# Threshold search over 16-bit halves of the probabilities, ranks with the counts added in PSUM, and one-hot tiles handed over in halves, in a two-layer attention and expert kernel

## The chip, the cores and the metric

One core of one Trainium2 chip runs the kernel. Time is device time in microseconds (us). TensorE is PE, VectorE DVE, ScalarE ACT, GpSimd POOL, and SyncE, which issues most transfers, SP.

## What is computed

Two layers act on x (2 x 512 tokens of 128 features) with a context of 2 x 77 rows. Each adds an attention over the context and then an expert layer. The change is in the first expert layer, in which each of 8 experts chooses its own 128 of the 1,024 tokens:

```python
N = B * S
k = int(CAPACITY_FACTOR * N / E)
xf = x.reshape(N, D)
route_prob = jax.nn.softmax(xf @ Ws + bs, axis=-1).T
route_vals, routes = jax.lax.top_k(route_prob, k)
xin = xf[routes]
h = jax.nn.gelu(jnp.einsum('ekd,edf->ekf', xin, W1) + b1[:, None, :])
out = jnp.einsum('ekf,efd->ekd', h, W2) + b2[:, None, :]
out = out * route_vals[..., None]
final = jnp.zeros((N, D), dtype=x.dtype).at[routes.reshape(-1)].add(out.reshape(-1, D))
```

So N = 1,024 and k = 128. Of tokens with equal probability, top_k takes the earlier.

## The kernel before

The program is written out by engine, each with its own queue in order, and semaphores between them. Tokens lie on 128 partitions in T = 8 tiles. `link` lets an engine wait for its own last instruction, where the next one reads its result.

The probabilities `pr` lie on 128 partitions x 8 tiles x 8 experts, in float32. For each expert the kernel looks for the largest value that at least 128 tokens reach. A positive float32 orders as its bit pattern does, so the search fixes the bits from the top, three a round, in `SEARCH` = 10 rounds. In a round DVE forms the 7 candidates of each expert, the best so far or'ed with 1 to 7 at the round's place (line 1487). It compares all probabilities with all candidates, 7 x 64 = 448 elements per partition (line 1489). PE counts by multiplying with a matrix of ones, eight matmuls summed over the tiles (line 1023), into bank 7 of PSUM. DVE zeroes the candidates with fewer than `CAP` = 128 (line 1509) and takes the maximum (line 1512). Behind the compare of each round, DVE does one piece of other work. In round 0 it is the copy `k1T` for the second layer, in rounds 2 to 9 a part of the split of the normalised x into three bf16 parts, `zp`, which ACT shares (lines 1502 and 1506).

PE also runs matmuls on ones whose results nobody reads (`keep_clock`, line 822): `KEEP["search"]` of them after the count of each round except the second, and `KEEP["ranks"]` after the ranks. They are called fillers here.

After the search two masks are written: `ge[:, 0]` for probabilities above the threshold and `ge[:, 1]` for those equal to it (lines 1514 and 1515). PE finds for every token how many marked tokens stand at or before it, for both masks at once: a triangular matrix within the tile (line 1035) and ones for the earlier tiles (line 1038). It counts the first mask (line 1042). DVE derives how many equal ones are still needed (`need`, line 1519), and from that the slot from 1 to 128 of each token at each expert, or 0 (lines 1521 to 1526). POOL meanwhile splits `pr` into three bf16 parts (`prp`, lines 546 to 548) for the gather.

From the slots DVE builds 64 one-hot tiles `S` of 128 x 128, one for each token tile and expert (line 1530), and signals after each eight. With them PE gathers the tokens of all experts (line 1061, six matmuls of 512 columns for each token tile) and their probabilities (line 1065), and turns the tiles for the way back (line 1054). The experts' matmuls and the second layer follow.

The first constants come from POOL (lines 442 to 491), between its waits for statistics: the triangular matrix `tri16`, the slot numbers, the digits of the search.

## Time and profile before

| | |
|---|---|
| three runs | 247.15, 247.80 and 248.56 us, median 247.8 |
| the profiled execution, in all | 246.77 us |
| its span, first to last instruction | 245.0 us |
| PE busy | 224.4 us, 1,616 matmuls |
| DVE busy | 179.5 us, 549 instructions |
| ACT, POOL busy | 122.6 us, 110.6 us |
| DMA | 11.99 MB, on average 49 GB/s |

The span is that of one execution taken with the hardware profiler; the 1.8 us around it belong to the time but show no instruction. An engine's busy time counts what it executes, not what the program waits for: an engine can be busy all the time and bound nothing, as PE is with its fillers.

### The profile page before, as it was taken

Reading aid. Unit: us, or ns where it says so; the run is one execution under the profiler, and the core shown is the slowest. Engines: PE = TensorE matmul, PEld = TensorE weight load, DVE = VectorE, ACT = ScalarE, POOL = GpSimd, SP = SyncE. Lnnn points to the kernel's source line nnn. Section 1 sums busy time; section 2 is a strip of 40 time slices with the busy share of each in tenths; the row PEclk is TensorE's granted clock in tenths of the full one; section 3 lists DMA queues with packets and bytes.
Section 4 is the critical chain, followed back from the end, with each engine's and each line's share of the span. In section 5 each row is a group of like instructions: output and inputs, shape, how many; then the busy total and the mean of one; then the engine's idle time right before and its main releaser. Section 6 shows DMA issues by size and latency. Waiting matters only on the chain.

```text
span 245.0 us, 4527 instructions
## 1 busy us (share of the span) xinstructions
PE 224.4 (92%) x1616; PEld 169.1 (69%) x1616; DVE 179.5 (73%) x549; ACT 122.6 (50%) x235; POOL 110.6 (45%) x135
## 2 busy tenths in 40 slices
PE   7789999999998667999899988998999999999984
PEld 2655788888885323566799975666877777777752
DVE  2797988998826887990465758799799965565674
ACT  2189554744636930155835320848754565545440
POOL 6378489679941002019700025020237667767710
PEclk9999999999999999999999999999999999999998
DMA  4908280000009800000000000000000000001001
GB/s 117 329 20 282 55 345 0 1 4 0 0 3 345 341 3 0 3 0 3 1 3 0 3 0 3 0 0 3 0 3 0 0 1 3 0 0 43 3 0 43
DMA packets 5354, 11.99 MB, mean 49 GB/s; under 512 B 565, under 2 KB 4181, under 8 KB 4693
## 3 DMA queue, kind: packets, MB, share of 16 engines
q1 hardware_dynamic: 5185, 11.19, 13.3%
q10 hardware_dynamic: 148, 0.52, 0.5%
q8 instruction: 13, 0.21, 0.4%
q14 instruction: 8, 0.07, 0.1%
HBM read 11.16 MB, written 0.52 MB: 48 GB/s over the span
## 4 chain that ended last, share of the span: by engine, by line
PE 60%; DVE 25%; POOL 4%; DMA 4%; ACT 3%; issue 3%; DVEq 0%; POOLq 0%; ACTq 0%
PE ps L1202 6%; PE ps L1204 5%; PE ps L1203 5%; PE ps L1061 4%; PE ps L1257 3%; PE ps L1254 3%; PE ps L1255 3%; PE ps L1242 3%; DMA xs<-in_x_dram 3%; PE ps L975 3%; DVE cmp L1489 3%; PE ps L1082 2%; PE ps L1092 2%; PE ps L938 2%; PE ps L1102 2%
## 5 line engine op out<-in xcount | busy, mean ns | idle before, releaser
L573 POOL TENSOR_TENSOR hw_lo<-hw,hw_hi 128x512 fp32r<-128x512 f32 x28 | 35.5, 1296 | 21.7 <-ACT hw_hi L790 21.7
L809 ACT ACTIVATE sg<-ps 128x512 f32<-128x512 f32 x34 | 20.1, 596 | 31.0 <-PE ps L1204 26.4
L1712 DVE TENSOR_TENSOR hw<-region,ps 128x512 f32<-128x512 f32 x32 | 21.2, 685 | 14.6 <-PE ps L1242 12.8
L1699 DVE TENSOR_TENSOR region<-sg,ps 128x512 f32<-128x512 f32 x34 | 23.1, 681 | 2.9 <-PE ps L1204 2.6
L822 PE MATMUL ps<-ones 128*128 128x512 bf16 x83 | 22.2, 403 | 1.0 <-POOL ones L442 1.0
L465 POOL TENSOR_SCALAR veps<-mv 128x4 f32<-128x4 f32 (+3 forms) x8 | 1.9, 238 | 40.1 <-DVE mv L1317 36.3
L790 ACT ACTIVATE hw_hi<-hw 128x512 fp32r<-128x512 f32 x32 | 18.9, 624 | 1.9 <-DVE hw L1712 1.8
L975 PE MATMUL ps<-U,region 128*128 128x128 f32 x160 | 19.2, 275 | 0.2 <-ACT region L657 0.2
L524 POOL TENSOR_TENSOR region<-region,rc 128x1024 f32<-128x1024 f32 x8 | 15.4, 1920 | 8.1 <-DVE rc L1420 5.5
L975 PEld LDWEIGHTS ps<-U,region 128*128 128x128 f32 x160 | 18.7, 192 | 0.4 <-issue 0.4
L714 ACT ACTIVATE region<-ps 128x1024 bf16<-128x1024 bf16 x8 | 8.3, 1034 | 18.9 <-PE ps L1054 18.9
L1254 PE MATMUL ps<-hw_hi,dn_lo 128*128 128x512 f32 x34 | 17.2, 506 | 0.0
L657 ACT ACTIVATE region<-ps 128x512 f32<-128x512 f32 x16 | 8.7, 596 | 14.8 <-PE ps L962 14.8
L1202 PE MATMUL ps<-z_hi,gate_hi 128*128 128x512 f32 x33 | 13.9, 422 | 0.5 <-DVE xs L1579 0.5
L1257 PE MATMUL ps<-hw_lo,dn_hi 128*128 128x512 f32 x34 | 13.6, 400 | 0.8 <-DVE hw_lo L1717 0.8
L1202 PE MATMUL ps<-z_hi,up_hi 128*128 128x512 f32 x33 | 13.0, 393 | 1.1 <-DVE region L1699 1.1
L1255 PE MATMUL ps<-hw_hi,dn_hi 128*128 128x512 f32 x34 | 13.4, 394 | 0.0
L1408 DVE TENSOR_REDUCE mx<-ps 128x12 f32<-128x924 f32 (+1 forms) x16 | 12.5, 780 | 1.1 <-PE ps L942 1.0
L728 ACT ACTIVATE wk<-ps,cl 128x128 f32<-128x128 f32 x32 | 9.3, 384 | 8.0 <-PE ps L1082 8.0
L1419 DVE TENSOR_REDUCE sm<-region 128x16 f32<-128x1232 f32 x8 | 11.4, 1431 | 2.4 <-ACT region L648 2.0
L1412 DVE TENSOR_TENSOR region<-ps,mx 128x924 f32<-128x924 f32 (+1 forms) x16 | 12.8, 800 | 0.5
L822 PEld LDWEIGHTS ps<-ones 128*128 128x128 bf16 x83 | 7.6, 102 | 8.1 <-issue 1.6
(294 smaller groups left out, 579.1 us busy)
## 6 DMA issues: line engine op xcount, KB each, us to landing
w1s<-in_w_dram SPq DMA_DIRECT2D x1, 2048.0 KB, 7.8
w2s<-in_w_dram SPq DMA_DIRECT2D x1, 2048.0 KB, 12.9
dn<-in_down_dram SPq DMA_DIRECT2D x1, 1088.0 KB, 8.1
gs<-in_gate_dram SPq DMA_DIRECT2D x1, 1088.0 KB, 5.0
us<-in_up_dram SPq DMA_DIRECT2D x1, 1088.0 KB, 9.0
wk<-in_w_kv_dram SPq DMA_DIRECT2D x1, 512.0 KB, 4.8
wqT<-in_wq_t_dram SPq DMA_DIRECT2D x1, 512.0 KB, 7.9
xs<-in_x_dram ACTq DMA_DIRECT2D x1, 512.0 KB, 6.8
```

The costliest lines, as they stand in the source:

```text
L524: g.tensor_tensor(pn[:, s, 0:H * JM].rearrange("p (h j) -> p h j", h=H), pe_[:, s, :, 0:JM], rc1[:, s].unsqueeze(2).broadcast_to([P, H, JM ...
L573: g.tensor_tensor(hw_lo[:, n % 3, :], hidden(n), hw_hi[:, n % 3, :].bitcast(F32), ALU.subtract)\
L790: a.activation(hw_hi[:, n % 3, :], hidden(n), ACT.Copy).then_inc(hwhi_ready, 1)
L809: a.activation(sg[:, n % 2, :], bank(gate_bank(n)), ACT.Silu).then_inc(sg_ready, 1)
L822: mm(bank(b), ones16[:], ones16[:].unsqueeze(1).broadcast_to([P, 4, P]), start=True, stop=True)
L975: ins = mm(bank(6 + s, 0, P), pT[:, s, c, :], U[:, b, c, :], start=(c == 0), stop=(c == NC - 1))
L1202: mm(to, hi[:, w], z_hi[:, r], start=True, stop=False)
L1254: mm(bank(6), dn_lo[:, w], hw_hi[:, k, :], start=(c == 0), stop=False)
L1255: mm(bank(6), dn_hi[:, w], hw_hi[:, k, :], start=False, stop=False)
L1257: mm(bank(6), dn_hi[:, w], hw_lo[:, k, :], start=False, stop=(c == CH)).then_inc(dn_done, 1)
L1699: v.tensor_tensor(hu[:, n % NHU, :], sg[:, n % 2, :], bank(up_bank(n)), ALU.mult).then_inc(hu_ready, 1)
L1712: v.tensor_tensor(hw[:, m % NHW, :], hu[:, n % NHU, :], bank(4 + m % 2), ALU.mult).then_inc(hw_ready, 1)
```

## The change

**Search.** The probabilities' bits are shifted up by one (`bits`), and their upper 16 bits are copied out as uint16 (`high`). Five rounds search the upper halves, with uint16 candidates and digits. Before round 5 the lower half comes in: `code` is 40,000 times the distance of the upper half from the threshold found, plus half of the lower 16 bits plus one (`low`), clamped to 0 to 65,535. So a smaller upper half gives 0, a larger one 40,000 or more, and an equal one its lower half. Five more rounds search `code`. Round 5 uses candidates that POOL made ahead. `cand`, `digits` and `best` are uint16 all through. The fillers per round go from 4 to 3.

**Ranks.** `after16` holds minus one where a token stands after another in its tile, `minus16` minus one everywhere. PE adds to the rank of equal ones the count of the first mask over all tiles, and gives for the first mask the negative count of those after. DVE then compares with `CAP` itself, without `need`, and with two instructions fewer. The masks are signalled apart, and PE starts with the first. The fillers after the ranks go from 14 to 9.

**Handing over.** `S_ready` is signalled after every four tiles, and PE waits for each half ahead of its three matmuls.

The diff, without the line that names the type:

```diff
@@ -29,7 +30,8 @@
 E0, F0 = 8, 512
 FC = F0 // P
 CAP = N // E0
-SEARCH = 10
+SEARCH, HALF = 10, 5
+FIRST_LO, ABOVE = 1, 40000
 NM = 7
 
 E1, I1 = 32, 64
@@ -44,7 +46,7 @@
 CATCH_UP = 14
 CUT = 8
 
-KEEP = {"start": 8, "context": 2, "softmax": 8, "search": 4, "ranks": 14, "probs": 2, "norm3": 10, "zhi": 3}
+KEEP = {"start": 8, "context": 2, "softmax": 8, "search": 3, "ranks": 9, "probs": 2, "norm3": 10, "zhi": 3}
 NHU, NHW = LEAD + 3, 3
 EPS = 1e-5
 
@@ -85,10 +87,12 @@
         ones16 = sb("ones16", [P, P], BF16)
         ones_row = sb("ones_row", [1, P])
         tri16 = sb("tri16", [P, P], BF16)
+        after16 = sb("after16", [P, P], BF16)
+        minus16 = sb("minus16", [P, P], BF16)
         slot_no = sb("slot_no", [P, P], BF16)
         pair_sel = sb("pair_sel", [2, P])
         digit_i = sb("digit_i", [P, NM], I32)
-        digits = sb("digits", [P, SEARCH, NM], I32)
+        digits = sb("digits", [P, HALF, NM], U16)
         esel = sb("esel", [3 * E1, CH * P], BF16)
         earlier = sb("earlier", [P, NG, NG])
         scan_keep = sb("scan_keep", [P, TB, E1])
@@ -140,11 +144,16 @@
         prp = sb("prp", [P, T, E0, 3], BF16)
         zr = wqT
         zp = sb("zp", [P, 3, T, P], BF16)
-        cand = sb("cand", [P, NM, E0], I32)
-        best = sb("best", [P, 2, NM + 1, E0])
+        cand = sb("cand", [P, 2, NM, E0], U16)
+        best = sb("best", [P, 3, NM + 1, E0], U16)
+        bits = sb("bits", [P, T, E0], I32)
+        halves = bits[:].rearrange("p t e -> p (t e)").bitcast(U16).rearrange("p (t e w) -> p t e w", t=T, w=2)
+        high = sb("high", [P, T, E0], U16)
+        low = sb("low", [P, T, E0])
+        above = sb("above", [P, T, E0])
+        code = sb("code", [P, T, E0], U16)
         cmp = sb("cmp", [P, NM, T, E0], BF16)
         ge = sb("ge", [P, 2, T, E0], BF16)
-        need = sb("need", [P, E0])
         ceq = sb("ceq", [P, T, E0])
         q1 = sb("q1", [P, T, E0])
         q2 = sb("q2", [P, T, E0])
@@ -477,6 +486,10 @@
             link(g.memset(tri16[:], 1.0))
             g.affine_select(out=tri16[:], in_=tri16[:], compare_op=ALU.is_ge, fill=0.0, base=0,
                             pattern=[[1, P]], channel_multiplier=-1)
+            link(g.memset(after16[:], 0.0))
+            g.affine_select(out=after16[:], in_=after16[:], compare_op=ALU.is_ge, fill=-1.0, base=0,
+                            pattern=[[1, P]], channel_multiplier=-1)
+            g.memset(minus16[:], -1.0)
             g.iota(slot_no[:], [[1, P]], base=1, channel_multiplier=0, allow_small_or_imprecise_dtypes=True)
             g.iota(digit_i[:], [[1, NM]], base=1, channel_multiplier=0)
             link(g.memset(earlier[:], 1.0))
@@ -486,9 +499,13 @@
             g.memset(scan_keep[:, :, 0:1], 0.0)
             pool.wait_ge(ln_stats, 1)
             first_rstd(TB, T).then_inc(ln_rstd, 1)
-            for k in range(SEARCH):
-                g.tensor_scalar(digits[:, k, :], digit_i[:], float(1 << 3 * (SEARCH - 1 - k)), None, ALU.mult)
-            g.memset(best[:], 0.0).then_inc(moe_consts_ready, 1)
+            for k in range(HALF):
+                ins = g.tensor_scalar(digits[:, k, :], digit_i[:], float(1 << 3 * (HALF - 1 - k)), None, ALU.mult)
+            link(ins)
+            g.tensor_scalar(cand[:, 1], digits[:, 0, :].unsqueeze(2).broadcast_to([P, NM, E0]), float(FIRST_LO), None,
+                            ALU.add)
+            g.memset(best[:, 2], float(FIRST_LO))
+            g.memset(best[:, 0:2], 0.0).then_inc(moe_consts_ready, 1)
 
             def low_parts(b):
 
@@ -540,7 +557,7 @@
             ln(T - 1, T, 4).then_inc(ln_rstd, 1)
 
 
-            pool.wait_ge(ge_ready, 1)
+            pool.wait_ge(ge_ready, 2)
             for part in range(2):
                 src = pr[:] if part == 0 else prr[:, 0]
                 link(g.tensor_copy(prp[:, :, :, part], src))
@@ -548,7 +565,7 @@
             g.tensor_copy(prp[:, :, :, 2], prr[:, 0]).then_inc(prp_ready, 1)
 
 
-            pool.wait_ge(S_ready, T)
+            pool.wait_ge(S_ready, 2 * T)
             for j, (whole, hi, lo) in enumerate(((gs, gate_hi, gate_lo), (us, up_hi, up_lo))):
                 pool.wait_ge(split_hi, j + 1)
                 for q in range(CUT):
@@ -1032,14 +1049,19 @@
 
             pe.wait_ge(ge_ready, 1)
             rank = bank(6, 0, 2 * T * E0).rearrange("p (g t e) -> p g t e", g=2, t=T)
-            mm(rank, tri16[:], ge[:], start=True, stop=False, skip_group_check=True)
+            above, ties = rank[:, 0], rank[:, 1]
+            mm(above, after16[:], ge[:, 0], start=True, stop=False, skip_group_check=True)
+            for k in range(T):
+                every = ge[:, 0, k, :].unsqueeze(1)
+                mm(ties, ones16[:], every.broadcast_to([P, T, E0]), start=False, stop=False, skip_group_check=True)
+                if k > 0:
+                    mm(above[:, 0:k, :], minus16[:], every.broadcast_to([P, k, E0]), start=False, stop=(k == T - 1),
+                       skip_group_check=True)
+            pe.wait_ge(ge_ready, 2)
+            ins = mm(ties, tri16[:], ge[:, 1], start=False, stop=False, skip_group_check=True)
             for k in range(T - 1):
-                for w in range(2):
-                    mm(rank[:, w, k + 1:T, :], ones16[:],
-                       ge[:, w, k, :].unsqueeze(1).broadcast_to([P, T - 1 - k, E0]),
-                       start=False, stop=(k == T - 2), skip_group_check=True)
-            for t in range(T):
-                ins = mm(bank(7, 64, E0), ones16[:], ge[:, 0, t, :], start=(t == 0), stop=(t == T - 1))
+                ins = mm(ties[:, k + 1:T, :], ones16[:], ge[:, 1, k, :].unsqueeze(1).broadcast_to([P, T - 1 - k, E0]),
+                         start=False, stop=(k == T - 2), skip_group_check=True)
             ins.then_inc(rank_done, 1)
             keep_clock(KEEP["ranks"], 3)
 
@@ -1055,8 +1077,8 @@
                 ins.then_inc(st_done, 1)
 
             for t in range(T):
-                pe.wait_ge(S_ready, t + 1)
                 for half in range(2):
+                    pe.wait_ge(S_ready, 2 * t + half + 1)
                     for part in range(3):
                         ins = mm(bank(half), zp[:, part, t, :],
                                  S[:, t, 4 * half:4 * half + 4, :].rearrange("p e s -> p (e s)"),
@@ -1482,16 +1504,27 @@
             v.tensor_tensor(pr[:], lg[:], bt(sm8[:, 2, :]), ALU.mult).then_inc(pr_ready, 1)
             dve.wait_ge(pr_ready, 1)
 
+            link(v.tensor_scalar(bits[:], pr[:].bitcast(I32), 1, None, ALU.logical_shift_left))
+            link(v.tensor_copy(high[:], halves[:, :, :, 1]))
+
             for k in range(SEARCH):
-                cur, nxt = best[:, k % 2], best[:, (k + 1) % 2]
-                link(v.tensor_tensor(cand[:], cur[:, 0, :].bitcast(I32).unsqueeze(1).broadcast_to([P, NM, E0]),
-                                     digits[:, k, :].unsqueeze(2).broadcast_to([P, NM, E0]), ALU.bitwise_or))
-                v.tensor_tensor(cmp[:], pr[:].unsqueeze(1).broadcast_to([P, NM, T, E0]),
-                                cand[:].bitcast(F32).unsqueeze(2).broadcast_to([P, NM, T, E0]), ALU.is_ge)\
-                 .then_inc(cmp_ready, 1)
+                cur, nxt, cnd = best[:, 2 if k == HALF else k % 2], best[:, (k + 1) % 2], cand[:, int(k == HALF)]
+                if k == HALF:
+                    thr = best[:, k % 2, 0, :].unsqueeze(1).broadcast_to([P, T, E0])
+                    link(v.tensor_tensor(above[:], high[:], thr, ALU.subtract))
+                    link(v.scalar_tensor_tensor(out=above[:], in0=above[:], scalar=float(ABOVE), in1=low[:], op0=ALU.mult,
+                                                op1=ALU.add))
+                    link(v.tensor_scalar(code[:], above[:], 0.0, 65535.0, ALU.max, ALU.min))
+                else:
+                    link(v.tensor_tensor(cnd, cur[:, 0, :].unsqueeze(1).broadcast_to([P, NM, E0]),
+                                         digits[:, k % HALF, :].unsqueeze(2).broadcast_to([P, NM, E0]), ALU.add))
+                half = high if k < HALF else code
+                v.tensor_tensor(cmp[:], half[:].unsqueeze(1).broadcast_to([P, NM, T, E0]),
+                                cnd.unsqueeze(2).broadcast_to([P, NM, T, E0]), ALU.is_ge).then_inc(cmp_ready, 1)
                 if k == 0:
                     dve.wait_ge(l1k_done, 1)
                     v.tensor_scalar(k1T[:], bank(3, 0, BJ), cl[:, 5:6], None, ALU.add).then_inc(l1k_ready, 1)
+                    v.tensor_scalar(low[:], halves[:, :, :, 0], 0.5, float(FIRST_LO), ALU.mult, ALU.add)
                 if k == 1:
                     dve.wait_ge(l1v_done, 1)
                     v.tensor_tensor(v1[:], bank(4, 0, 2 * P, J).rearrange("p (b d) -> p b d", b=B),
@@ -1508,27 +1541,25 @@
                 dve.wait_ge(cnt_done, k + 1)
                 link(v.scalar_tensor_tensor(out=cur[:, 1:NM + 1, :],
                                             in0=bank(7, 0, NM * E0).rearrange("p (m e) -> p m e", m=NM),
-                                            scalar=float(CAP), in1=cand[:].bitcast(F32), op0=ALU.is_ge, op1=ALU.mult))
+                                            scalar=float(CAP), in1=cnd, op0=ALU.is_ge, op1=ALU.mult))
                 link(v.tensor_reduce(nxt[:, 0, :], cur.rearrange("p m e -> p e m"), X, ALU.max))
             thr = best[:, SEARCH % 2, 0, :].unsqueeze(1).broadcast_to([P, T, E0])
-            v.tensor_tensor(ge[:, 0], pr[:], thr, ALU.is_gt)
-            v.tensor_tensor(ge[:, 1], pr[:], thr, ALU.is_equal).then_inc(ge_ready, 1)
+            v.tensor_tensor(ge[:, 0], code[:], thr, ALU.is_gt).then_inc(ge_ready, 1)
+            v.tensor_tensor(ge[:, 1], code[:], thr, ALU.is_equal).then_inc(ge_ready, 1)
             dve.wait_ge(rank_done, 1)
-            dve.wait_ge(ge_ready, 1)
+            dve.wait_ge(ge_ready, 2)
             rank = bank(6, 0, 2 * T * E0).rearrange("p (g t e) -> p g t e", g=2, t=T)
-            link(v.tensor_scalar(need[:], bank(7, 64, E0), -1.0, float(CAP), ALU.mult, ALU.add))
-            nb = need[:].unsqueeze(1).broadcast_to([P, T, E0])
-            v.tensor_tensor(q1[:], rank[:, 1], nb, ALU.is_le)
-            link(v.tensor_tensor(ceq[:], rank[:, 1], nb, ALU.min))
-            v.tensor_tensor(q2[:], q1[:], ge[:, 1], ALU.mult)
+            v.scalar_tensor_tensor(out=q1[:], in0=rank[:, 1], scalar=float(CAP), in1=ge[:, 1], op0=ALU.is_le, op1=ALU.mult)
+            link(v.tensor_scalar(ceq[:], rank[:, 1], float(CAP), None, ALU.min))
+            v.tensor_tensor(q2[:], q1[:], ge[:, 0], ALU.add)
             link(v.tensor_tensor(ceq[:], rank[:, 0], ceq[:], ALU.add))
-            link(v.tensor_tensor(q2[:], q2[:], ge[:, 0], ALU.add))
             link(v.tensor_tensor(slot[:], q2[:], ceq[:], ALU.mult))
 
             for t in range(T):
                 for e in range(E0):
                     ins = v.tensor_scalar(S[:, t, e, :], slot_no[:], slot[:, t, e:e + 1], None, ALU.is_equal)
-                ins.then_inc(S_ready, 1)
+                    if e % 4 == 3:
+                        ins.then_inc(S_ready, 1)
             dve.wait_ge(l1m_done, 1)
             v.tensor_copy(c1[:], bank(5, 256, BJ))
             v.tensor_copy(M1[:], bank(5, 0, BJ)).then_inc(l1m_ready, 1)
```

In the order of the instructions, three places. The first is DVE between rounds 4 and 5 of the search. `best` is the threshold so far, `cmp` the comparison; before:

```order
L1512 TENSOR_REDUCE best<-best 128x8 [waits dve_step]
L1487 TENSOR_TENSOR cand<-best,digits 128x56 [waits dve_step]
L1489 TENSOR_TENSOR cmp<-pr,cand 128x448 [waits dve_step]
L1502 TENSOR_TENSOR wqT<-z,zp 128x256 [waits zp_hi]
L1509 SCALAR_TENSOR_TENSOR best<-ps,cand 128x56 [waits cnt_done]
L1512 TENSOR_REDUCE best<-best 128x8 [waits dve_step]
```

and with the change:

```order
L1545 TENSOR_REDUCE best<-best 128x8 [waits dve_step]
L1514 TENSOR_TENSOR above<-high,best 128x64 [waits dve_step]
L1515 SCALAR_TENSOR_TENSOR above<-above,low 128x64 [waits dve_step]
L1517 TENSOR_SCALAR code<-above 128x64 [waits dve_step]
L1522 TENSOR_TENSOR cmp<-code,cand 128x448 [waits dve_step]
L1535 TENSOR_TENSOR wqT<-z,zp 128x256 [waits zp_hi]
L1542 SCALAR_TENSOR_TENSOR best<-ps,cand 128x56 [waits cnt_done]
L1545 TENSOR_REDUCE best<-best 128x8 [waits dve_step]
```

Three instructions, each waited for, stand where the candidates were formed; the compare reads `code`.

The second is PE behind the last filler of the search (`ge` are the masks), before:

```order
L1035 MATMUL ps<-ge,tri 128x128 [waits ge_ready]
L1038 MATMUL ps<-ge,ones 128x56 x2
L1038 MATMUL ps<-ge,ones 128x48 x2
L1038 MATMUL ps<-ge,ones 128x40 x2
L1038 MATMUL ps<-ge,ones 128x32 x2
L1038 MATMUL ps<-ge,ones 128x24 x2
L1038 MATMUL ps<-ge,ones 128x16 x2
L1038 MATMUL ps<-ge,ones 128x8 x2
L1042 MATMUL ps<-ge,ones 128x8 x8
L822 MATMUL ps<-ones 128x512 x14
L1061 MATMUL ps<-region,zp 128x512 [waits ident16_ready,S_ready,prp_ready,zp_ready]
L1061 MATMUL ps<-region,zp 128x512 x5
```

and now, from the last of the 16 matmuls that need only the first mask (line 1053 once, 1056 eight times, 1058 seven times) to the first of the gather:

```order
L1058 MATMUL ps<-ge,minus 128x56
L1061 MATMUL ps<-ge,tri 128x64 [waits ge_ready]
L1063 MATMUL ps<-ge,ones 128x56
L1063 MATMUL ps<-ge,ones 128x48
L1063 MATMUL ps<-ge,ones 128x40
L1063 MATMUL ps<-ge,ones 128x32
L1063 MATMUL ps<-ge,ones 128x24
L1063 MATMUL ps<-ge,ones 128x16
L1063 MATMUL ps<-ge,ones 128x8
L839 MATMUL ps<-ones 128x512 x9
L1083 MATMUL ps<-region,zp 128x512 [waits ident16_ready,S_ready,prp_ready,zp_ready]
```

The wait for the second mask stands at line 1061, with 8 matmuls behind 16.

The third is DVE from the masks to the first one-hot tile (`region` holds the tiles), before:

```order
L1514 TENSOR_TENSOR ge<-pr,best 128x64 [waits dve_step]
L1515 TENSOR_TENSOR ge<-pr,best 128x64
L1519 TENSOR_SCALAR need<-ps 128x8 [waits ge_ready,rank_done]
L1521 TENSOR_TENSOR q<-ps,need 128x64 [waits dve_step]
L1522 TENSOR_TENSOR ceq<-ps,need 128x64
L1523 TENSOR_TENSOR q<-q,ge 128x64 [waits dve_step]
L1524 TENSOR_TENSOR ceq<-ps,ceq 128x64
L1525 TENSOR_TENSOR q<-q,ge 128x64 [waits dve_step]
L1526 TENSOR_TENSOR slot<-q,ceq 128x64 [waits dve_step]
L1530 TENSOR_SCALAR region<-slot_no,slot 128x128 [waits dve_step]
```

and now:

```order
L1547 TENSOR_TENSOR ge<-code,best 128x64 [waits dve_step]
L1548 TENSOR_TENSOR ge<-code,best 128x64
L1552 SCALAR_TENSOR_TENSOR q<-ps,ge 128x64 [waits ge_ready,rank_done]
L1553 TENSOR_SCALAR ceq<-ps 128x64
L1554 TENSOR_TENSOR q<-q,ge 128x64 [waits dve_step]
L1555 TENSOR_TENSOR ceq<-ps,ceq 128x64
L1556 TENSOR_TENSOR slot<-q,ceq 128x64 [waits dve_step]
L1560 TENSOR_SCALAR region<-slot_no,slot 128x128 [waits dve_step]
```

The 8-element instruction and one of 64 elements are gone between the ranks and the tiles.

## Rows read from the trace of the kernel before

**Rows 1.** The page: span, and the chain of waits by engine.
```profile
span 245.0 us, 4527 instructions
...
PE 60%; DVE 25%; POOL 4%; DMA 4%; ACT 3%; issue 3%; DVEq 0%; POOLq 0%; ACTq 0%
```

**Rows 2.** Busy time by stretch: search, its second round, gather; columns in the first line.
```profile
core 0: us, PE busy (x) PEld busy (x) DVE busy (x) ACT busy (x) POOL busy (x), PEclk, DMA share, GB/s
76.96:96.01 19.05, 12.32 (x122) 5.39 (x120) 16.59 (x50) 10.63 (x20) 0.00 (x0) 1.00 0.40 170
79.10:81.00 1.90, 1.02 (x13) 0.76 (x12) 1.66 (x5) 1.84 (x6) 0.00 (x0) 1.00 1.05 448
100.24:115.10 14.86, 14.83 (x164) 9.19 (x165) 9.45 (x58) 6.15 (x6) 5.78 (x9) 1.00 0.01 2
```

**Rows 3.** Timeline (start us, length us), one round of the search, DVE and PE.
```profile
82.93 0.62 DVE L1489 TENSOR_TENSOR cmp<-pr,cand 128x448 bf16<-128x448 f32 x1
83.47 0.42 DVE L1502 TENSOR_TENSOR wqT<-z,zp 128x256 f32<-128x256 f32 x1
...
83.61 0.38 PE L1023 MATMUL ps<-cmp,ones 128*128 128x56 bf16 x8 [0.66 <-DVE cmp L1489]
...
84.03 0.22 DVE L1509 SCALAR_TENSOR_TENSOR best<-ps,cand 128x56 f32<-128x56 f32 x1
84.28 0.27 DVE L1512 TENSOR_REDUCE best<-best 128x8 f32<-128x64 f32 x1
...
84.58 0.22 DVE L1487 TENSOR_TENSOR cand<-best,digits 128x56 int32<-128x56 int32 x1
```

**Rows 4.** VectorE's groups by line and shape (xcount | busy us, mean ns).
```profile
L1489 DVE TENSOR_TENSOR cmp<-pr,cand 128x448 bf16<-128x448 f32 x10 | 6.3, 626 | 0.3
...
L1512 DVE TENSOR_REDUCE best<-best 128x8 f32<-128x64 f32 x10 | 2.7, 268 | 0.3
...
L1545 DVE TENSOR_TENSOR y<-y,region 128x128 f32<-128x128 f32 x8 | 2.3, 293 | 0.3
...
L1546 DVE CAST region<-y 128x128 bf16<-128x128 f32 x8 | 1.8, 226 | 0.3
```

**Rows 5.** Timeline of the first round of the search.
```profile
77.75 0.37 DVE L1494 TENSOR_SCALAR k1T<-ps,cl 128x154 f32<-128x154 f32 x1
```

**Rows 6.** Timeline from the last round to the first gather matmuls.
```profile
96.01 0.22 DVE L1514 TENSOR_TENSOR ge<-pr,best 128x64 bf16<-128x64 f32 x1
96.15 0.22 DVE L1515 TENSOR_TENSOR ge<-pr,best 128x64 bf16<-128x64 f32 x1
...
96.43 0.23 PE L1035 MATMUL ps<-ge,tri 128*128 128x128 bf16 x1
...
97.05 3.18 PE L822 MATMUL ps<-ones 128*128 128x512 bf16 x14
...
97.23 0.17 DVE L1519 TENSOR_SCALAR need<-ps 128x8 f32<-128x8 f32 x1 [0.86 <-PE ps L1042]
...
97.95 0.29 POOL L548 CAST prp<-prr 128x64 bf16<-128x64 f32 x1
...
98.22 0.22 DVE L1525 TENSOR_TENSOR q<-q,ge 128x64 f32<-128x64 f32 x1
98.47 0.23 DVE L1526 TENSOR_TENSOR slot<-q,ceq 128x64 f32<-128x64 f32 x1
98.73 10.50 DVE L1530 TENSOR_SCALAR region<-slot_no,slot 128x128 bf16<-128x128 bf16 x64
...
100.27 1.45 PE L1061 MATMUL ps<-region,zp 128*128 128x512 bf16 x6
```

**Rows 7.** Timeline of POOL's constants, and of the wait behind them.
```profile
13.19 0.24 POOL L477 MEMSET tri<- 128x128 bf16 x1
13.50 0.36 POOL L478 TENSOR_SCALAR_AFFINE_SELECT tri<-tri 128x128 bf16<-128x128 bf16 x1
...
16.02 0.19 POOL L471 TENSOR_SCALAR veps<-mv 128x4 f32<-128x4 f32 x1 [0.97 <-DVE mv L1317]
```

More of the change, by code:

```diff
@@ L11 @@
 I32 = mybir.dt.int32
+U16 = mybir.dt.uint16
 F32R = mybir.dt.float32r
```

## The prediction

> **What bounds the kernel now.** I read the page's chain of waits first, then the busy time by stretch, then the timeline of the stretch that is changed. The chain gives TensorE 60% and VectorE 25% of 245.0 us [rows 1]: it passes from one engine to the other by stage, so the stage has to be looked at, not the totals. The search runs from 76.96 to 96.01, 19.05 us in ten rounds, 1.905 us each, with DVE busy 16.59 us and PE 12.32 us [rows 2]. One round is a closed loop [rows 3]: the candidates (start 84.58), 0.25 us later the compare (0.62), 0.06 us after its end PE's eight count matmuls (0.38), 0.04 us later the masked product (0.22), then the maximum (start 84.28), and 0.30 us later the next candidates. Nothing outside the loop holds it: the fifth DVE instruction of the round, the 128x256 subtraction, runs beside the count and ends at 83.89, while the product starts at 84.03. PE's fillers stand behind the count and end before the next compare does, since PE still shows 0.66 us idle. So each nanosecond off the compare is one off the round, ten times.
>
> After the search, both masks are written, PE ranks them from 96.43, DVE starts on the result at 97.23, runs seven short instructions until 98.73, and then writes 64 one-hot tiles in 10.50 us, 0.163 us from start to start [rows 6]. PE fills with 14 matmuls that begin at 97.05 and end at 100.23 (3.18 us) and starts the gather at 100.27 [rows 6]. The eighth tile ends at 98.73 + 7 x 0.163 + 0.25 = 100.12, so PE's fillers, not DVE, set that start by about 0.1 us. From there PE is busy 14.83 of 14.86 us [rows 2], while DVE needs 8 x 0.163 = 1.31 us for each eighth of the tiles and PE 1.86 us: only the first tile's wait counts.
>
> **The change, part by part.** *The compares.* They keep 448 elements, but every operand is now two bytes wide. The group costs 626 ns with four-byte inputs [rows 4]. No row has a VectorE instruction with two tensor inputs of two bytes, so the cost lies between 626 ns (nothing gained) and a halved share per element. That share comes from the rows: 448 elements take 626 ns and the masks' 64 take 0.22 us [rows 4, 6], so (626 - 220)/384 = 1.06 ns each. The nearest row that beats this is the 128x128 cast at 226 ns against 293 ns for the same size with two inputs [rows 4]: 67 ns less, which is 64 elements at 1.05, two at a time. I take the same here, since the operands' inner rows are contiguous: 626 - 224 x 1.05 = 391 ns, ten times 0.235 us, **-2.35 us**. The Trainium skill has a rule for just this case (Vector Engine (DVE) Microarchitecture Reference, section 5.1): two results per cycle where all inputs and the output are of two bytes and step by one; an estimate by it is 224 cycles of 0.96 GHz less, 0.233 us. No run here shows it yet.
>
> *The candidates* are of two bytes as well, 56 elements. If they too ran two at a time they would lose 28 x 1.05 = 29 ns in nine rounds, 0.26 us. I count nothing: one of their inputs repeats each digit eight times, which is not the contiguous reading of the compare. The same section of the Trainium skill speaks against a gain here: one element read again and again as an input of such an instruction ran at one result per cycle; by it the term is 0, by the two-byte rule alone it would be -0.26. The product reads PSUM in four bytes and the maximum, 268 ns [rows 4], reads with a stride; both keep their time in the sum.
>
> *Ahead of the first round* come a shift of 64 elements and a copy of its upper halves, each waited for. The nearest row with 64 elements is 0.22 us, and 0.25 from start to start (98.22 to 98.47) [rows 6]; a 128-element cast of 226 ns [rows 4] bounds them from above, half the mask's 0.22 from below. Two times 0.25, **+0.50 us** (0.25 to 0.56). *At the sixth round* a subtraction, a multiply-add and a clamp, 64 elements each, take the place of the candidates: 3 x 0.25 - 0.25, **+0.50 us** (0.3 to 0.6). *The lower halves* are made in the first round, behind the 0.37 us copy [rows 5]. That copy starts 0.09 us before the compare ends; with 0.3 us until the next can start and 0.22 for it, DVE is free 0.43 us after the compare, and the count lets the product go 0.48 us after it [rows 3]: nothing, by 0.05 us. If PE's count were not there it would cost 0.2.
>
> *The masks* are handed over one by one. PE can start when the first is there, 96.15 - 96.01 = 0.14 us earlier. A matmul of 512 columns takes 0.216 us of PE's time: 14 take 3.18, the gather's six 1.45, eight more 1.73 [rows 6]. Before, 23 rank and count matmuls run from 96.43 to the first filler's real start, 100.23 - 14 x 0.216 = 97.21, so 0.034 us each; now there are 24, of which 16 need only the first mask and cover the second one's 0.14 us. -0.14 + 0.03 = **-0.11 us**. POOL's split of the probabilities waits for the second mask as before; it ended at 98.24 [rows 6], 2.03 us ahead of the gather, which comes 1.2 us nearer to it.
>
> *After the ranks*, two of DVE's seven instructions go: the 8-element one (0.17, 0.20 with its wait) and one of 64 elements (0.25 from start to start), so 1.50 becomes 1.05 us. The first gather matmul needs four tiles in place of eight, 4 x 0.163 = 0.65 us less. That would be 1.10 us, from a start that the fillers held 0.1 us late. Five fillers go: 5 x 0.216 = 1.08 us. Nine end 1.94 us after the rank matmuls; four tiles are there after 0.04 + 1.05 + 3 x 0.163 + 0.25 + 0.06 = 1.89. So the fillers still set it and the gain is theirs, **-1.08 us**. The second four tiles come 0.65 us after the first, and PE's three matmuls on those take 3 x 0.216 = 0.65: no new wait, at most 0.05 us once.
>
> *POOL's constants*: a memset, a select and a memset more, 0.31 + 0.36 + 0.24 = 0.91 us, ahead of the instruction at 16.02 in front of which POOL waits 0.97 us [rows 7]: hidden. Behind it the digits are five instructions fewer and three others more. If that idle time were less, 0.1 us or so would reach the statistics of x. Removing one filler per round costs and gives nothing while PE waits for the compare.
>
> Sum: -2.35 + 0.50 + 0.50 - 0.11 - 1.08 = **-2.54 us**. The profiled execution took 246.77 us in all, which gives 244.2. It was 1.0 us quicker than the median of the three runs, 247.8, and the later runs will be medians, so I move the median by the same sum: **245.3 us**. What follows the gather is a chain through PE with all its loads long landed, and moves as a whole.
>
> **The rivals.** *The compare gains nothing* (16-bit integers in and bf16 out, or the repeated rows, keep it at one element at a time). For it: no row shows a two-input instruction do otherwise. Against: the cast does. Then the sum is -0.19 and the time 247.6; no change.
>
> *The tail's gain is eaten*: PE's first matmuls wait for the tiles, or POOL's parts come late. Against: the sums above leave 0.05 us and 0.8 us. At half the gain, 0.54 us lost, 245.9; still faster.
>
> *The clock falls*, the one that ends on the other side. One filler of four goes from each round. PE's clock reads 1.00 in every stretch [rows 2], also in the second round, where PE has no fillers and is busy 1.02 of 1.90 us, 54%. Now an ordinary round has 1.24 - 0.216 = 1.02 us of work (12.32 in ten rounds is 1.23 each) in 1.67, 61%, and the sixth 1.02 in 2.17, 47%, less than any before. If the clock fell to its lower level, 1.2 GHz, there and came back only during the fillers after the ranks, PE's times would double: five counts of 0.38, +1.9; the ranks, +0.8; nine fillers, 9 x 0.216, +1.94: 4.64 us, less the gain of 2.54, **249.9 us**. It decides the sign from 2.54 us on. Against it: the dense stretch before the search, and seven rounds at 61% where 54% was borne once.
>
> **How the numbers follow.** A measurement of this kernel tells about 0.5%, 1.24 us, from no change, so faster means below 246.6. The forecast has a chance of 0.76, the eaten tail 0.06, no gain in the compare 0.12, the clock 0.06. Faster 0.80 (the first two, a little less for the noise), same 0.14, slower 0.06. The range starts at 243.8: the sum with the candidates' 0.26 and the short ends of the added instructions (0.45 in all), from a base as low as the profiled run, 1.0 below the median. It ends at 247.3, which takes in the eaten tail, the long ends, and the part of the no-gain case in which the base lies 0.3 or more below its median; 249.9 lies outside.
>
> **What would show it.** Right: compares of 390 ns, rounds of 1.67 us, the sixth 2.17, the search from the first candidates to the first mask 17.2 us, the first gather matmul 2.7 us after the second mask's end (96.37 to 100.27, 3.90, before), the granted clock at 1.00, and the stretch behind that unchanged in length. Wrong: compares still at 626 ns, a DVE or PE wait named for the tiles between the halves, or a clock below 1.00 from the sixth round on.

## Result, and the profile after

The changed kernel takes **245.53 us** (median of 5 runs, 245.3 to 245.73) beside 247.8 for the kernel before (5 runs, 247.15 to 249.1): ratio 0.9896, 95% interval 0.9864 to 0.9929. That is 2.3 us by the medians and 1.8 to 3.4 by the interval: faster, 0.2 us above the forecast.

The page after, its first line and its chain of waits by engine:

```profile
span 243.5 us, 4505 instructions
...
PE 63%; DVE 23%; POOL 4%; ACT 3%; issue 3%; DMA 2%; SPq 0%; DVEq 0%; POOLq 0%; ACTq 0%
```

Busy time by stretch, of the search, its sixth round, and the first 15 us of the gather:

```profile
core 0: us, PE busy (x) PEld busy (x) DVE busy (x) ACT busy (x) POOL busy (x), PEclk, DMA share, GB/s
77.80:94.96 17.16, 10.19 (x111) 4.51 (x111) 14.73 (x54) 10.11 (x20) 0.00 (x0) 1.00 0.41 173
84.71:86.87 2.16, 1.03 (x11) 0.42 (x11) 1.85 (x7) 2.16 (x3) 0.00 (x0) 1.00 0.07 30
97.98:113.00 15.02, 15.02 (x167) 9.35 (x168) 10.24 (x63) 6.33 (x7) 5.33 (x8) 1.00 0.01 1
```

The second row is the sixth round with what stands ahead of its compare, from the fifth compare's start to the sixth's. The search is 1.89 us shorter than in [rows 2], at the same granted clock of 1.00. VectorE's groups in the search (xcount | busy us, mean ns | idle):

```profile
L1542 DVE SCALAR_TENSOR_TENSOR best<-ps,cand 128x56 uint16<-128x56 f32 x10 | 2.2, 217 | 1.3
L1522 DVE TENSOR_TENSOR cmp<-code,cand 128x448 bf16<-128x448 uint16 x5 | 2.0, 392 | 0.2
L1522 DVE TENSOR_TENSOR cmp<-high,cand 128x448 bf16<-128x448 uint16 x5 | 2.0, 391 | 0.2
L1519 DVE TENSOR_TENSOR cand<-best,digits 128x56 uint16<-128x56 uint16 x9 | 2.0, 217 | 0.3
```

The compare went from 626 ns [rows 4] to 391; product and candidates kept their times. The hand-over behind the search:

```profile
94.96 0.19 DVE L1547 TENSOR_TENSOR ge<-code,best 128x64 bf16<-128x64 uint16 x1
95.07 0.18 DVE L1548 TENSOR_TENSOR ge<-code,best 128x64 bf16<-128x64 uint16 x1
...
95.87 2.10 PE L839 MATMUL ps<-ones 128*128 128x512 bf16 x9
96.05 0.23 DVE L1552 SCALAR_TENSOR_TENSOR q<-ps,ge 128x64 f32<-128x64 f32 x1 [0.80 <-PE ps L1063]
...
96.44 0.41 POOL L564 TENSOR_TENSOR prr<-prr,prp 128x64 f32<-128x64 f32 x1
96.44 0.22 DVE L1554 TENSOR_TENSOR q<-q,ge 128x64 f32<-128x64 f32 x1
...
97.09 1.23 DVE L1560 TENSOR_SCALAR region<-slot_no,slot 128x128 bf16<-128x128 bf16 x7
...
97.98 0.38 PE L1083 MATMUL ps<-region,zp 128*128 128x512 bf16 x1
```

The gather starts 2.73 us after the second mask's end (3.90 before), as its fillers end. From `pr` to the gather's start it is 97.98 - 77.08 = 20.90 us, 2.67 less than the 23.57 before (76.70 to 100.27). But from there to the end it is 145.5 us and was 144.7. Some 20 us behind the gather's start, at the first expert's output `y`, stands this (timeline, first POOL, then DVE and PE):

```profile
107.67 5.79 POOL L573 TENSOR_TENSOR gate_lo<-gs,gate_hi 128x272 fp32r<-128x272 f32 x8 [10.46 <-DVE region L1560]
...
113.40 5.80 POOL L573 TENSOR_TENSOR up_lo<-us,up_hi 128x272 fp32r<-128x272 f32 x8
...
117.27 0.29 DVE L1573 TENSOR_TENSOR y<-ps,b2s 128x128 f32<-128x128 f32 x1 [4.28 <-PE ps L1114]
117.60 1.69 DVE L1574 TENSOR_SCALAR y<-y,pv 128x128 f32<-128x128 f32 x1
119.32 0.23 DVE L1575 CAST region<-y 128x128 bf16<-128x128 f32 x1
...
120.52 0.84 PE L1124 MATMUL ps<-region 128*128 128x128 bf16 x12 [1.49 <-DVE region L1578]
120.69 0.29 DVE L1574 TENSOR_SCALAR y<-y,pv 128x128 f32<-128x128 f32 x1
```

L1574 takes 0.29 us for every other expert (the last line) and **1.69** for the first. It ends at 119.29, and POOL's run of eight subtractions, which shares neither data nor a semaphore with it, at 119.20. The same place before:

```profile
115.06 5.81 POOL L556 TENSOR_TENSOR up_lo<-us,up_hi 128x272 fp32r<-128x272 f32 x8
...
119.90 0.33 DVE L1543 TENSOR_SCALAR y<-y,pv 128x128 f32<-128x128 f32 x1
120.26 0.69 DVE L1544 CAST region<-y 128x128 bf16<-128x128 f32 x1
...
121.92 0.84 PE L1102 MATMUL ps<-region 128*128 128x128 bf16 x12 [0.60 <-DVE region L1547]
```

There the multiply lost 0.04 us and the cast 0.46, and the cast ends (120.95) just behind POOL's run (120.87). So the wait was 0.50 us and is 1.40: 0.90 of the gain was given back in a place that neither the diff nor a semaphore touches. Where POOL's run stands follows from the kernel: POOL waits for the last tile (its first subtraction starts at 107.67, 0.09 us behind it) and then needs 16 subtractions, 11.5 us. Tiles handed over in fours bring PE's work forward, but not the last tile and so not POOL's run. Counted from `pr`, the first `y` comes 2.68 us earlier than before (117.27 and 119.57), the end of POOL's run only 2.05 (119.20 and 120.87). That is 0.63 of the 0.90. The other 0.27 comes with the multiply, which got in between two of POOL's subtractions before and doesn't now, so that the whole cast follows behind the run.

An account that leaves out the start: `pr` stands 64.7 to 64.8 us behind POOL's first statistics in the profiles of all variants, but these came anywhere from 11.94 (before) to 14.13 us, with the loads. From `pr` on:

```
                           before   after   difference
pr -> gather's start        23.57   20.90   -2.67
pr -> first y, PE's start   45.22   43.44   -1.78
pr -> end                  168.3   166.4    -1.9
```

### The profile page after: what moved, and what is told of

It is laid out like the page before. It is cut to its first block, busy times and chain, and to the rows that moved or that the text cites. A ratio compares the mean times of both kernels' runs of the same rounds, so it can differ in the third digit from the quotient of the medians.

```text
span 243.5 us, 4505 instructions
## 1 busy us (share of the span) xinstructions
PE 222.6 (91%) x1603; PEld 169.4 (70%) x1603; DVE 178.2 (73%) x552; ACT 122.4 (50%) x235; POOL 110.6 (45%) x135
## 4 chain that ended last, share of the span: by engine, by line
PE 63%; DVE 23%; POOL 4%; ACT 3%; issue 3%; DMA 2%; SPq 0%; DVEq 0%; POOLq 0%; ACTq 0%
PE ps L1224 6%; PE ps L1226 5%; PE ps L1225 5%; PE ps L1083 4%; PE ps L1279 3%; PE ps L1264 3%; PE ps L1276 3%; PE ps L1277 3%; PE ps L992 3%; PE ps L1104 2%; PE ps L1114 2%; PE ps L955 2%; PE ps L1124 2%; DMA wk<-in_w_kv_dram 2%; DVE sm L1441 2%
## 5 line engine op out<-in xcount | busy, mean ns | idle before, releaser
L839 PE MATMUL ps<-ones 128*128 128x512 bf16 x69 | 18.8, 401 | 1.0 <-POOL ones L451 1.0
L1276 PE MATMUL ps<-hw_hi,dn_lo 128*128 128x512 f32 x34 | 17.2, 505 | 0.0
L1226 PE MATMUL ps<-z_hi,gate_lo 128*128 128x512 f32 x33 | 12.9, 391 | 0.0
```

Of the source, the lines that this page charges most:

```text
L839: mm(bank(b), ones16[:], ones16[:].unsqueeze(1).broadcast_to([P, 4, P]), start=True, stop=True)
L1226: return mm(to, lo[:, w], z_hi[:, r], start=False, stop=True)
L1276: mm(bank(6), dn_lo[:, w], hw_hi[:, k, :], start=(c == 0), stop=False)
```

## The experiments

Each ran beside the kernel before on the same chip; its median there was 248.02 (e1 to e4), 247.66 (e5 to e8) and 248.1 (e9 to e12). "From `pr` on" is the span less the time of `pr`, from the variant's one profile. Against the kernel before, the timed differences came out 0.1 to 0.9 us larger than these (for the change 2.3 against 1.9). The figure of the kernel before rests on one profiled execution. Between variants of one of these three groups the two agree to 0.2, once to 0.5 (e4).

**The theory**: a VectorE instruction of one source waits at `y` for POOL's subtractions, and the tail's gain is lost there. **The rivals**: the loss was scatter of one execution; the multiply is slow for a reason of its own, the first use of its operand for instance; or the loss came with the masks' new order.

**e1_again**, the changed kernel once more.

> The changed kernel once more, as the base for the others on the same chip. In its profile one VectorE instruction, the first expert's 128x128 TENSOR_SCALAR at line 1574, took 1.69 us where the others take 0.29, and it ended 0.1 us after POOL's last subtraction of up_lo. If that belongs to the change, it shows here again, at 1.2 to 1.8 us, and the kernel before shows 0.7 us at most in its place. If it was chance in one profile, it is gone. Time 245.3 to 245.8 either way if before is at 247.8.

Measured 245.79 (0.9916, 0.9893 to 0.994).

```profile
96.51 0.32 POOL L564 TENSOR_TENSOR prr<-prr,prp 128x64 f32<-128x64 f32 x1
96.52 0.39 DVE L1554 TENSOR_TENSOR q<-q,ge 128x64 f32<-128x64 f32 x1
...
117.84 1.69 DVE L1574 TENSOR_SCALAR y<-y,pv 128x128 f32<-128x128 f32 x1
```

The 1.69 us is there again, and with 1.68 and 1.70 in e4 and e8 below, so it is no scatter. A second such place shows: `q<-q,ge` took 0.39 us and POOL's subtraction its usual 0.32, where in the profile after it was 0.22 and POOL 0.41. Both start within 0.01 us, and one of them pays (in e4, where VectorE starts 0.02 us ahead, it is POOL, with 0.39). The tiles then come later and PE waits 0.17 us for them.

**e2_pool_later**: the last three of POOL's eight subtractions go behind its first statistics of the next layer.

```diff
-for q in range(CUT):
+for q in range(CUT if j == 0 else CUT - 3):
...
-ins.then_inc(gate_split, 1)
+if j == 0:
+    ins.then_inc(gate_split, 1)
...
 ln(t0, t1, 5 + count).then_inc(ln_rstd, 1)
+if count == 0:
+    for q in range(CUT - 3, CUT):
+        r = slice(CHS * P // CUT * q, CHS * P // CUT * (q + 1))
+        ins = g.tensor_tensor(up_lo[:, r], us[:, r], up_hi[:, r].bitcast(F32), ALU.subtract)
+    ins.then_inc(gate_split, 1)
```

> The changed kernel, with the last three of POOL's eight subtractions for up_lo (0.72 us each) moved behind its first rstd of the second layer. Theory A, VectorE waits for POOL at a shared access to SBUF: POOL now ends at about 117.0, ahead of the first expert's VectorE work at 117.3, line 1574 takes 0.29 us in all eight places, and the time falls by 0.8 to 1.4 us against the repeated change. Theory B, that instruction is slow for another reason (first use of its operand, for instance): it still takes 1.7 us, and the time stays within 0.2 us. Risk to both: the moved work delays a wait at 142 to 152 us, up to 0.5 us.

Measured **244.74** (0.9878, 0.9851 to 0.9906), 1.05 less than e1; from `pr` on 1.03 less.

```profile
117.64 0.29 DVE L1580 TENSOR_SCALAR y<-y,pv 128x128 f32<-128x128 f32 x1
...
139.77 2.19 POOL L583 TENSOR_TENSOR up_lo<-us,up_hi 128x272 fp32r<-128x272 f32 x3
139.92 0.91 DVE L1600 SCALAR_TENSOR_TENSOR p<-ps,rstd,c 128x77 f32<-128x77 f32 x4 [1.56 <-POOL rstd L475]
140.86 0.47 DVE L1603 TENSOR_REDUCE sm<-p 128x4 f32<-128x308 f32 x1
141.37 0.92 DVE L1604 TENSOR_TENSOR p<-p,sm 128x308 f32<-128x308 f32 x1
```

The multiply is back at 0.29 us and 1.40 are won there; its operand is used here for the first time as well, so that rival is out. But 0.44 go again at the new place: `p<-p,sm`, two inputs in SBUF, takes 0.92 us instead of 0.48, and ends 0.33 behind POOL's run (142.29 and 141.96). The reduction with one input and the multiply-add out of PSUM, beside the same run, keep their times.

**e3_before_pool_later**, the same edit to the kernel before.

> The kernel before with the same three subtractions moved. Theory A: the cast at line 1544 falls from 0.69 to 0.23 us and the TENSOR_SCALAR ahead of it from 0.33 to 0.29, a gain of 0.5 us, so less than in the changed kernel, because there the experts start 0.6 us earlier against POOL. Theory B: no gain in either.

Measured 247.45 (0.9977, 0.9959 to 0.9996): 0.57 less. In its trace multiply and cast are at 0.29 and 0.23 us (0.50 won, as expected), and `p<-p,sm` at 0.92 (0.44 lost, which the expectation left out). From `pr` on only 0.13 is left, and the runs' interval, 0.1 to 1.0, holds that as well. The kernel before had little to win here; the changed one has 1 us.

**e5_fillers_14** and **e7_eight_tiles**, the tail's own two parts taken back in the changed kernel:

```diff
-KEEP = {... "ranks": 9, ...}
+KEEP = {... "ranks": 14, ...}
```
```diff
+pe.wait_ge(S_ready, 2 * t + 2)
 for half in range(2):
-    pe.wait_ge(S_ready, 2 * t + half + 1)
```

> The changed kernel with 14 fillers after the ranks in place of 9. If the fillers and not the tiles set the start of the gather, as the sum has it, the first gather matmul comes 5 x 0.216 = 1.08 us later against the masks (3.96 us after the first mask's start in place of 3.02) less at most 0.1, but the first expert's VectorE work then starts 1.08 us later against POOL only if POOL's start, which hangs on the tiles, stays: the TENSOR_SCALAR that waits for POOL falls from 1.69 to about 0.6 us, which gives all of it back. So I expect the time within 0.2 us of the repeated change. The rival, that the fillers cost what they last wherever POOL stands, has it 1.0 us slower.

> The changed kernel, with PE waiting for eight tiles as before; nine fillers stay. The eighth tile is there 0.04 + 1.05 + 7 x 0.163 + 0.25 + 0.06 = 2.54 us after the ranks, the fillers end after 1.94: PE stands 0.6 us, and the gather starts 0.6 us later. As with more fillers, the wait for POOL at line 1574 shortens by as much (from 1.69 to 1.1 us). If that is so the time does not change, and the handing over in halves gives nothing in this kernel; if the waits are independent, 0.6 us slower.

Measured 245.58 (0.9902, 0.9872 to 0.9932) and 245.75 (0.991, 0.9877 to 0.9943): no change beside 245.53 that four runs each could tell. From each trace the gather's start and the multiply, e5 first:

```profile
98.87 1.46 PE L1083 MATMUL ps<-region,zp 128*128 128x512 bf16 x6
...
113.56 5.79 POOL L573 TENSOR_TENSOR up_lo<-us,up_hi 128x272 fp32r<-128x272 f32 x8
...
118.48 0.94 DVE L1574 TENSOR_SCALAR y<-y,pv 128x128 f32<-128x128 f32 x1
```
```profile
98.98 1.46 PE L1083 MATMUL ps<-region,zp 128*128 128x512 bf16 x6 [0.82 <-DVE region L1560]
...
113.75 5.79 POOL L573 TENSOR_TENSOR up_lo<-us,up_hi 128x272 fp32r<-128x272 f32 x8
...
118.59 1.03 DVE L1574 TENSOR_SCALAR y<-y,pv 128x128 f32<-128x128 f32 x1
```

Counted from `pr`, the gather starts 0.93 and 0.82 us later than in the profile after, but the multiply ends only 0.17 and 0.15 us later, at 119.42 and 119.62, 0.07 and 0.08 behind POOL's run. What the hand-over gains, the wait takes. Taken back one at a time, the five fillers and the half tiles cost nothing in this kernel.

**e9_halves_alone** and **e10_halves_pool_later**: tiles in fours and nine fillers put into the kernel before, without and with POOL's three subtractions later (the diff's lines on `S_ready` and `"ranks": 9`, and those of e2).

> The kernel before with one part of the change alone: the tiles handed over in fours and nine fillers after the ranks. DVE's seven instructions stay, so four tiles are there 0.04 + 1.50 + 0.49 + 0.25 + 0.06 = 2.34 us after the ranks, and the gather starts 0.70 us earlier than before. POOL starts on its subtractions when all tiles are there, as before, so the first expert's work meets it 0.70 us earlier. If VectorE then waits until POOL is through, the wait grows by 0.70 us (the two instructions that took 0.69 and 0.33 us in the kernel before now take 1.7 together), and the time is that of the kernel before within 0.2 us. The rival, that waits there were an accident of the changed kernel: 0.7 us faster.

> The same, with POOL's last three subtractions for up_lo moved behind its first rstd of the second layer. If the wait for POOL took the gain, it comes out here: 0.70 for the gather and 0.57 for the wait of the kernel before (measured with the move alone), 1.2 to 1.3 us faster than before. The rival: 0.6 us faster, as with the move alone.

Measured 247.22 (0.9964, 0.9942 to 0.9986) and 246.39 (0.9941, 0.9918 to 0.9964). e9's trace:

```profile
117.00 5.80 POOL L556 TENSOR_TENSOR up_lo<-us,up_hi 128x272 fp32r<-128x272 f32 x8
...
121.21 0.96 DVE L1544 TENSOR_SCALAR y<-y,pv 128x128 f32<-128x128 f32 x1
122.20 0.68 DVE L1545 CAST region<-y 128x128 bf16<-128x128 f32 x1
```

The wait is 0.67 + 0.45 = 1.12 us and was 0.50, and both ends stand 0.1 us behind an end of one of POOL's instructions. The masks are those of the kernel before, so their new order isn't what makes it. The gather starts 0.47 us earlier than before, counted from `pr` (23.10 and 23.57), and not 0.70, since PE waits 0.68 us for the fourth tile. From `pr` on the halves alone bring 0.1 us, with POOL later 0.8, so the step between them is 0.7, and 0.8 by the runs. The mechanism holds. The size against the kernel before doesn't: I expected e9 within 0.2 us of it, and its runs are 0.35 to 1.4 us faster; e10, expected 1.2 to 1.3 faster, is at 1.7 (0.9 to 2.0) by the runs and at 0.8 by the trace. Where e9's other 0.8 us by the medians, 0.2 at least, come from stays open; the trace shows them nowhere behind `pr`.

**e4_four_bytes**: everything of the change, but the operands of the compares in four bytes.

```diff
-digits = sb("digits", [P, HALF, NM], U16)
+digits = sb("digits", [P, HALF, NM])
...
-code = sb("code", [P, T, E0], U16)
+code = sb("code", [P, T, E0])
```

(likewise `cand`, `best` and `high`)

> The changed kernel with high, code, cand, digits and best as float32 in place of uint16: the same instructions and waits, four bytes wide. If the gain of the search comes from two-byte operands alone, the compare is back at 626 ns, the rounds at 1.90 us, and the time rises by 2.35 to 2.5 us against the repeated change, so this kernel stands at 247.8 to 248.1, at or above the kernel before minus its tail gain. If the two-byte compare gained something else too (less contention, a smaller fixed part), the difference is larger. The masks return to 0.22 us each, which adds 0.03 us.

Measured 248.88 (1.0033, 1.0013 to 1.0053), 3.09 more than e1. The compares are at 625 and 624 ns, which accounts for 2.34. The trace shows one more thing, the clock:

```profile
78.45:80.36 1.91, 1.03 (x11) 0.42 (x11) 1.72 (x7) 1.88 (x6) 0.00 (x0) 1.00 1.02 437
80.36:82.31 1.95, 1.27 (x12) 1.25 (x12) 1.65 (x5) 1.89 (x6) 0.00 (x0) 0.72 1.00 429
82.31:84.39 2.08, 1.75 (x13) 0.66 (x11) 1.66 (x5) 2.05 (x4) 0.00 (x0) 0.50 1.02 429
84.39:90.61 6.22, 3.49 (x35) 1.25 (x33) 5.43 (x18) 4.10 (x6) 0.00 (x0) 0.98 0.14 58
90.61:98.19 7.58, 5.51 (x44) 2.02 (x44) 6.42 (x19) 0.00 (x0) 0.00 (x0) 0.77 0.00 0
```

The granted clock is the third number from the end of a row: it fell in the second and third round, to 0.50 (1.2 of 2.4 GHz), came back, and fell again in the seventh and eighth. Ahead of the first fall stood a round with 1.03 us of PE's work in 1.91. The kernel before has four fillers in the first round, 1.38 us of work in 1.90, and no such fall, and the changed one has the same 1.03 us in 1.66. One such round doesn't decide it: from 86.30 to 88.70 and on to 90.61 PE was busy 1.03 us each time at a clock of 1.00, and it fell only behind them. A round at the lower clock lasts up to 2.08 us instead of 1.91. From the first candidates to the first mask the search is 19.99 us (78.20 to 98.19), 0.49 more than 17.16 + 2.34, and some 0.4 of that stands in the four rounds with the fallen clock. From `pr` on this trace is 2.55 longer than e1's; the runs put it 0.5 higher, which stays open.

**e6_no_search_fillers**, no fillers in the search rounds.

```diff
-KEEP = {... "search": 3, ...}
+KEEP = {... "search": 0, ...}
```

> The changed kernel without fillers in the search. With float32 operands and three fillers in rounds of 1.90 us the clock fell to half twice, for some 2 us each, and cost 0.2 us each time. If the fillers are what keeps the clock, it now falls to 0.5 in the second or third round and stays there: the count takes 0.55 us in place of 0.38 (as it did there), seven or eight rounds 1.84 in place of 1.67, the ranks about twice 0.8, and the nine fillers behind them 3.9 in place of 1.95 unless it is back by then: 2.5 to 4.5 us slower than the repeated change. The rival, that the count and the weight loads suffice: no change at all, since PE waits for the compare in every round.

Measured 247.39 (0.9985, 0.9963 to 1.0007), 1.8 more than e5, beside the same runs of the kernel before, and less than the 2.5 to 4.5 expected.

```profile
79.50:82.00 2.50, 2.06 (x19) 1.68 (x20) 2.05 (x7) 2.44 (x7) 0.00 (x0) 0.54 1.03 436
82.00:96.18 14.18, 4.12 (x62) 2.96 (x59) 10.85 (x39) 5.73 (x8) 0.00 (x0) 0.50 0.17 73
96.50:100.70 4.20, 4.20 (x33) 2.14 (x34) 2.98 (x18) 0.00 (x0) 1.54 (x5) 0.56 0.00 0
```

At 0.50 the eight count matmuls take 0.55 us instead of 0.38, and a round 1.84. The clock is back up only with the last of the nine fillers (0.56 on average over the last row). The gather starts 23.95 us after `pr`, 3.05 later than after, but the run loses less, since the multiply's wait shrinks from 1.40 to 0.24 us. What costs PE time ahead of the gather is partly free as well.

**e8_digits_spread**: the digits stored for every expert, so that no input of the candidates repeats an element in its inner row.

```diff
-                                         digits[:, k % HALF, :].unsqueeze(2).broadcast_to([P, NM, E0]), ALU.add))
+                                         digits[:, k % HALF], ALU.add))
```

> The changed kernel with the digits stored for all eight experts (56 elements a round, made by POOL in five longer instructions), so that no input of the candidates repeats an element. By the two-byte rule the candidates fall from 217 to about 188 ns in nine rounds, 0.26 us in all, and by the Trainium skill's section 5.1 of the Vector Engine (DVE) Microarchitecture Reference it was the repeated element that kept them at one result per cycle. The rival, that such short instructions are at a floor whatever their operands: 217 ns as before. POOL's five instructions grow from 0.29 to some 0.45 us each, 0.8 us in all, in front of a wait of 1.33 us: nothing on the path.

Measured 245.47 (0.9891, 0.9857 to 0.9925).

```profile
L1519 DVE TENSOR_TENSOR cand<-best,digits 128x56 uint16<-128x56 uint16 x9 | 1.7, 187 | 0.3
```

The candidates go from 217 to 187 ns, 0.27 us in nine rounds, for the repeated element alone. The runs show 0.1 us of it against e5, no more than scatter; from `pr` on its trace is 0.25 shorter than e5's.

**e11_together** puts e2 and e8 together, starts POOL's split of the probabilities at the first mask, and swaps the two instructions `q<-q,ge` and `ceq<-ps,ceq`, so that the one with two SBUF inputs misses POOL's subtraction. **e12_together_8** has eight fillers instead of nine.

```diff
-pool.wait_ge(ge_ready, 2)
+pool.wait_ge(ge_ready, 1)
...
-v.tensor_tensor(q2[:], q1[:], ge[:, 0], ALU.add)
-link(v.tensor_tensor(ceq[:], rank[:, 0], ceq[:], ALU.add))
+v.tensor_tensor(ceq[:], rank[:, 0], ceq[:], ALU.add)
+link(v.tensor_tensor(q2[:], q1[:], ge[:, 0], ALU.add))
```

> The changed kernel with the late subtractions (measured: 1.05 us faster), the digits spread over the experts (187 in place of 217 ns in nine rounds, 0.27 us), and one more thing: in four of six profiles the sum of two SBUF tensors at line 1554 took 0.39 in place of 0.22 us, beside a subtraction of POOL. Here it stands one instruction later, and POOL starts with the first mask in place of the second, 0.11 us earlier, so that they miss each other: 0.17 us where they met. Together 1.3 to 1.5 us faster than the changed kernel, 244.2 to 244.5 where that stands at 245.6.

> The same with eight fillers after the ranks. The ninth ends at about the time at which the four tiles are there (1.94 against 1.89 us), so one fewer gives 0.05 to 0.1 us at the most, and costs nothing in the clock, which reads 1.00 there. So the same time as with nine, within 0.15 us.

Measured **244.21** (0.985, 0.9827 to 0.9872) and **244.08** (0.9839, 0.9818 to 0.9859). From e12's trace:

```profile
96.10 0.23 DVE L1560 TENSOR_TENSOR ceq<-ps,ceq 128x64 f32<-128x64 f32 x1
96.24 0.22 DVE L1561 TENSOR_TENSOR q<-q,ge 128x64 f32<-128x64 f32 x1
...
97.85 1.24 PE L1089 MATMUL ps<-region,zp 128*128 128x512 bf16 x5 [0.44 <-DVE region L1566]
...
117.25 0.29 DVE L1580 TENSOR_SCALAR y<-y,pv 128x128 f32<-128x128 f32 x1
```

Neither of the first two places pays any more (whether the swap or POOL's earlier start freed the first isn't separated); the third, `p<-p,sm`, still takes 0.93 us. Both beat both kernels: e12 the one before by 4.0 us, 3.5 to 4.5 by the interval. From e11 to e12, 0.13 us, nothing can be told: PE waits for the fourth tile instead of a filler.

## Where the prediction was right and wrong

- **The compares** (-2.35): right, 391 ns as forecast. e4 confirms that the width alone does it. By the Trainium skill's rule for two-byte operands (Vector Engine (DVE) Microarchitecture Reference, section 5.1) the estimate was 393 ns; the row agrees.
- **The candidates** (0): right, 217 ns before and after. e8 shows that the repeated element is the reason, 30 ns each, where I had 29.
- **Ahead of the first round, and the sixth** (+0.50 each): right; `pr` to the first candidates went from 0.26 to 0.72 us, the sixth round takes 2.16 (2.17 forecast), and the search 17.16 (17.2).
- **The lower halves and POOL's constants** (hidden): right. The constants were nearer than thought to showing: POOL's wait behind them went from 0.97 to 0.18 us.
- **The masks and the tail up to the gather** (-1.19): right as far as it went, 2.73 us from the second mask to the gather where 2.7 stood. The whole part from `pr` to the gather sums to -2.67 measured, -2.54 forecast.
- **"What follows the gather is a chain through PE ... and moves as a whole": wrong.** This is the step that failed. It read only PE's side. The first expert's output also goes through VectorE, which stood 0.50 us in the shadow of POOL's run already; the traces of before had shown that (0.69 us for a cast of the form that takes 0.226 in [rows 4]), and the sum left it out. Of the tail's 1.2 us, 0.90 went there: 1.9 from `pr` on in place of 2.67. e2, e5, e7, e9 and e10 show it from both sides.
- **The number** still came out, 245.53 against 245.3, and in part by luck. The trace's own difference, applied to the median as I did, would give 245.9; the 0.4 between is within the runs' interval, and I can't attribute it.
- **The rivals.** "The tail's gain is eaten" came true in effect, nearly in full instead of half, but not by tiles or late parts. "The compare gains nothing" fell. "The clock falls" did not happen, yet was nearer than 0.06: with rounds of 1.91 us instead of 1.67 the same three fillers let it fall (e4). So the faster compare seems to be what makes the fourth filler dispensable, though the kernel before was not run with three. The price that I gave for it, 4.64 us, was too high: a round's count lost 0.17 us at half clock and not 0.38, masks to gather 1.5 and not 2.7, and 1.16 of the sum went into the shorter wait at `y` (e6: 1.8 us with the clock at 0.50 from the second round to the fillers).

## What to carry to other kernels

Before counting a gain on one engine as a gain to the end, look at the next places where another engine's result joins, and there at instructions that take longer than others of their group: a maximum far above the mean (1.69 us against 0.29) is a wait that no semaphore and no idle time shows. Long back-to-back POOL runs belong where VectorE does reductions or reads PSUM, not beside casts, multiplies and two-input operations from SBUF. And fillers are sized to the round that they stand in: change either one and look at the granted clock again.
